# Window attention of one layer: scores and value mix as 64x64 matmuls for each head

**Trace summary.** One profiled execution on the slowest core, in us unless ns is written; L12 is line 12 of the kernel. 1 busy time (PEld: TensorE's weight loads), 2 busy tenths in 40 slices (PEclk: granted clock), 3 DMA queues, 4 the chain that ended last, 5 costly groups with the idle time before them and its releaser, 6 DMA issues.

```text
span 6283.7 us, 242999 instructions
## 1 busy us (share of the span) xinstructions
PE 5867.6 (93%) x99786; PEld 5069.4 (81%) x99786; DVE 5932.0 (94%) x12727; ACT 5982.4 (95%) x12538; POOL 4456.5 (71%) x5041
## 2 busy tenths in 40 slices
PE   5999999999999999999999999999999999999998
PEld 4888778888788887888877888778888788887787
DVE  8999999999999999999999999999999999999998
ACT  6999999999999999999999999999999999999998
POOL 6777777777777777777777777777767767677776
PEclk9999999999999999999999999999999999999999
DMA  1101111011110011110111101111001111011110
GB/s 48 43 3 43 43 44 43 4 42 43 44 43 23 23 43 44 43 44 2 43 44 43 44 3 43 44 43 44 20 26 44 43 44 43 3 43 43 44 43 23
DMA packets 20750, 226.24 MB, mean 36 GB/s; under 512 B 2272, under 2 KB 2656, under 8 KB 2912
## 3 DMA queue, kind: packets, MB, share of 16 engines
q1 hardware_dynamic: 18720, 208.74, 8.3%
q10 hardware_dynamic: 832, 0.86, 0.0%
HBM read 106.84 MB, written 102.76 MB: 33 GB/s over the span
## 4 chain that ended last, share of the span: by engine, by line
PE 50%; ACT 39%; issue 8%; DVE 2%; DMA 0%; ACTq 0%; POOL 0%; DVEq 0%; POOLq 0%
ACT v_hi L508 11%; ACT p_hi L456 7%; ACT q_hi L456 6%; PE ps_s L338 6%; PE ps_s L339 6%; PE ps_s L340 6%; ACT pt L456 4%; PE ps_v L338 3%; PE ps_v L339 3%; PE ps_v L340 3%; ACT exps L498 3%; PE ps_t L394 3%; PE ps_q L338 3%; PE ps_q L339 3%; PE ps_q L340 3%
## 5 line engine op out<-in xcount | busy, mean ns | idle before, releaser
L622 DVE SCALAR_TENSOR_TENSOR v_lo<-ps_v,v_hi 64x256 f16<-64x256 f32 x4108 | 1725.3, 420 | 94.3 <-ACT v_hi L508 52.6
L508 ACT ACTIVATE v_hi<-ps_v 64x256 f16<-64x256 f32 x4108 | 1555.4, 379 | 92.9 <-PE ps_o L340 27.3
L735 POOL TENSOR_TENSOR xn_lo<-xt,xn_hi 128x392 f16<-128x392 f32 x1047 | 933.7, 913 | 934.8 <-ACT xn_hi L456 933.2
L338 PE MATMUL ps_s<-k_hi,q_hi 128*128 128x49 f16 x8192 | 1502.9, 230 | 34.9 <-DVE shifted L595 34.6
L339 PE MATMUL ps_s<-k_lo,q_hi 128*128 128x49 f16 x8192 | 1513.3, 231 | 0.0
L340 PE MATMUL ps_s<-k_hi,q_lo 128*128 128x49 f16 x8192 | 1513.3, 231 | 0.0
L338 PE MATMUL ps_v<-w_hi,xn_hi 128*128 128x128 f16 x8216 | 1427.6, 219 | 8.7 <-DVE v_lo L622 8.7
L340 PE MATMUL ps_v<-w_hi,xn_lo 128*128 128x128 f16 x8216 | 1428.6, 219 | 5.4 <-issue 5.2
L339 PE MATMUL ps_v<-w_lo,xn_hi 128*128 128x128 f16 x8216 | 1427.7, 219 | 0.0
L743 POOL TENSOR_TENSOR probs<-exps,rsum 128x392 f32<-128x392 f32 x1026 | 866.2, 844 | 534.1 <-DVE rsum L605 502.6
L456 ACT ACTIVATE p_hi<-probs 64x392 f16<-64x392 f32 x2054 | 1094.5, 533 | 12.0
(11 more groups left out here) (78 smaller groups left out, 16508.9 us busy)
## 6 DMA issues: line engine op xcount, KB each, us to landing
img<-x_dram SPq DMA_DIRECT2D x66, 1568.0 KB, 8.9
out_dram<-img SPq DMA_DIRECT2D x64, 1568.0 KB, 5.9
w_f<-qk_wt_dram ACTq DMA_DIRECT2D x1, 512.0 KB, 11.5
w_f<-v_wt_dram ACTq DMA_DIRECT2D x1, 256.0 KB, 18.9
group_mean<-grp_dram ACTq DMA_DIRECT2D x1, 64.0 KB, 18.5
select<-sel_dram ACTq DMA_DIRECT2D x1, 12.2 KB, 18.3
```

Of the source, the lines that this page charges most:

```text
L338: mm(o, stat[0], mov[0], start=first, stop=False)
L508: f = nc.scalar.activation(v_hi[64 * h:64 * h + 64, g % 2, odd::2, DH * h:DH * h + DH], src[:, :, DH * h:DH * h + DH], ACT.Relu)
L622: f = V.scalar_tensor_tensor(v_lo[at_h], src[:, :, DH * h:DH * h + DH], 0.0, v_hi[at_h], ALU.max, ALU.subtract)
L735: G.tensor_tensor(out=slotted(xn_lo[:, kind, t, :], r * NW * SLOT), in0=by_window(xt[:, n % XT_BUFFERS, :]), in1=slotted(xn_hi[:, kind, t, ...
```

**Old kernel.**

| | us |
|---|---|
| median time of 2 runs | 6286.16 (6286.13 to 6286.2) |
| span of the profiled execution | 6283.7 |
| TensorE matmul busy | 5867.6 (93%) |
| TensorE weight load busy | 5069.4 (81%) |
| VectorE busy | 5932.0 (94%) |
| ScalarE busy | 5982.4 (95%) |
| GpSimd busy | 4456.5 (71%) |
| mean granted TensorE clock | 0.998 |

**Task.**

```
x = x + attention(_gn(x))
qk = einsum('bchw,oc->bohw', x, qk_w); v = relu(einsum('bchw,oc->bohw', x, v_w))
attn = softmax(einsum('bhnd,bhmd->bhnm', q, k) * SCALE)      # HEADS 4, DH 64, N 49
o = einsum('bhnm,bhmd->bhnd', attn, v)
out = merge_r(win_attn(part_r(qk), part_r(v))) + merge_c(win_attn(part_c(qk), part_c(v)))
```

**Change tried.** Each window's scores and mix are computed as six matmuls on 64x64 stationary blocks instead of three on 128x128: for each of the three products first head 0 (partitions 0 to 63 of the operands and of PSUM), then head 1 (partitions 64 to 127). The two heads lie in opposite quarters of the array. The buffers, their zeros and all other stages stay as they are. Ahead of the scores and ahead of the mix of each step one weight load of a 128x128 block is added, whose weights no matmul uses (`settle`).

```diff
@@ -224,8 +224,8 @@
         def in_rows(bank, dilated, w):
 
             if dilated:
-                return view(bank[:, :], w, [[SIDE, WS], [NW, WS]])
-            return view(bank[:, :], WS * w, [[SIDE, WS], [1, WS]])
+                return view(bank, w, [[SIDE, WS], [NW, WS]])
+            return view(bank, WS * w, [[SIDE, WS], [1, WS]])
 
         def rows(a, dilated, r):
 
@@ -339,6 +339,10 @@
                 mm(o, stat[0], mov[1], start=False, stop=False)
                 return mm(o, stat[1], mov[0], start=False, stop=last)
 
+            def settle():
+
+                nc.tensor.ldweights(w_hi[:, 0, 0:P], tile_position=(0, 0))
+
             def project(bank, dil, r, hp, col):
                 for c in range(TILES):
                     w = slice(col + P * hp, col + P * hp + P)
@@ -381,9 +385,17 @@
                 if not dil:
                     pe.wait_ge(s_klo, at.keys(g))
                 pe.wait_ge(s_shift, at.step(g - 1))
+                settle()
                 for w in range(NW):
-                    f = three(ps_s[:, w * TOK:w * TOK + TOK], (q_hi[:, g % 2, w, :], q_lo[:, g % 2, w, :]),
-                              [tokens(a[:, hp, :], dil, r, w) for a in (k_hi, k_lo)], True, True)
+                    heads = []
+                    for h in range(2):
+                        o = slice(64 * h, 64 * h + 64)
+                        khi, klo = [tokens(a[o, hp, :], dil, r, w) for a in (k_hi, k_lo)]
+                        qhi, qlo = [a[o, g % 2, w, 64 * h:64 * h + 64] for a in (q_hi, q_lo)]
+                        heads.append((ps_s[o, w * TOK:w * TOK + TOK], ((qhi, khi), (qhi, klo), (qlo, khi))))
+                    for n in range(3):
+                        for o, terms in heads:
+                            f = mm(o, *terms[n], start=n == 0, stop=n == 2)
                 f.then_inc(s_scores, 1)
 
             def turn(at, g):
@@ -411,10 +423,18 @@
                 pe.wait_ge(s_add, at.step(g - 1))
                 pe.wait_ge(s_pt, at.step(g))
                 pe.wait_ge(s_vlo, at.step(g))
+                settle()
                 for w in range(NW):
                     t = slice(w * TOK, w * TOK + TOK)
-                    f = three(in_rows(ps_o, dil, w), (v_hi[:, g % 2, w, :], v_lo[:, g % 2, w, :]),
-                              (pt[:, g % 2, 0, t], pt[:, g % 2, 1, t]), True, True)
+                    heads = []
+                    for h in range(2):
+                        o = slice(64 * h, 64 * h + 64)
+                        phi, plo = [pt[o, g % 2, k, t] for k in range(2)]
+                        vhi, vlo = [a[o, g % 2, w, 64 * h:64 * h + 64] for a in (v_hi, v_lo)]
+                        heads.append((in_rows(ps_o[o, :], dil, w), ((vhi, phi), (vhi, plo), (vlo, phi))))
+                    for n in range(3):
+                        for o, terms in heads:
+                            f = mm(o, *terms[n], start=n == 0, stop=n == 2)
                 f.then_inc(s_mix, 1)
 
             def step(at, g, span=None):
```

**Effect.** The edit cost 5.8% of the run time.

| | before | after |
|---|---|---|
| median time, us | 6286.16 | 6649.05 (6647.62 to 6650.47, 2 runs) |
| ratio to before, 95% interval | | 1.0578 (1.0552 to 1.0603) |
| span of the profiled execution, us | 6283.7 | 6645.8 |
| mean granted TensorE clock | 0.998 | 0.984 |

The changed kernel is slower by 363 us. That is the forecast direction and inside the forecast range, but little more than a third of the forecast 964 us.

The account below looks back on a forecast made before the run. ScalarE was taken to bound plain steps, TensorE dilated ones. Plain 1.33 + 0.5 - 0.66 = 1.17 us and dilated 0.81 us, times 512 each, gave about 1000 us more, 7290; predicted 7250 us, range 6450 to 8350.

Parts of the forecast that it names:

- one term of the sum: Both kinds of step: each matmul issue costs 28 ns whatever the tile, so a pair of heads costs 56 ns.
- 0.66 us of rest for TensorE: Plain step, last scores to next projection: 0.69 us against 28 ns, so 0.66 us of slack, subtracted from the added cost.
- the price of a switch: Each change of form waits for part of a 0.19 us matmul in flight: 0.12 us, 0.5 us a step for four.
- a way to end near 6320 us: Pair costs one issue, form changes vanish in slack, nearly vanish in dilated steps; within 2% got 0.14.
- a pair of heads as two issues: Scores and mix: heads side by side cost 56 ns a pair, or the stream's own time where longer.
- 1.33 us: Plain step, scores and mix: 48 more issues at 28 ns add 1.33 us, before slack.
- 0.31 us: Dilated step, mix: from about 43 ns each to 56 ns, adding 0.31 us.
- 1.17 us of a plain step: Plain step total: 1.33 for issues plus 0.5 for form changes less 0.66 of slack, times 512.
- 0.81 of a dilated one: Dilated step total: 0.31 us for the mix plus 0.5 us for four form changes, times 512.
- let the dilated scores stay at 92 ns: Dilated scores: 92 ns each, above 56, so unchanged if heads run side by side; one after the other would double them.

**Why the prediction was right in its direction and wrong in its size.**

The forecast was 7250 us (6450 to 8350); measured were 6649.05, 363 us more than before and not 964. The range held the time. The direction and its ground held; one term of the sum was far too large, and two effects were not in it: TensorE running out of instructions during the image transfers, and the falls of its clock.

**Main cause, shown.** The change makes TensorE switch between its 128x128 and its 64x64 form four times a step, and each switch leaves about 0.1 us: 91 and 93 ns into the 64x64 form, 108 and 109 ns out of it. With these four switches alone in the kernel before, by one small 64x64 matmul ahead of each of the two stages, the time rose by 249 us to 6535.88 (ratio 1.0393, 1.0376 to 1.0410); by an estimate from 28 ns each, some 30 us of this are those small matmuls themselves. The extra weight loads alone cost nothing (6289.16 us, ratio 1.0003). In the full change the switches are 0.40 us of each step (91, 93, 108 and 109 ns). An image has 16 plain steps, 0 to 15, and 16 dilated ones, 16 to 31. The dilated steps, in which TensorE was already busy without a rest, take 0.42 us more each (steps 21 to 28: 6.44 where it was 6.03); times 512 that is 215 of the 363 us, 205 of them the switches. The Trainium skill, page "TensorEngine Tiling (Array Packing)", section "Key Properties", says that a change of the tiling mode, and not only of the tile, drains TensorE; the gaps here agree, and put a price of about 0.1 us on it.

**Right: what bounded the kernel before, and TensorE's rest in the plain steps.** The prediction said that ScalarE sets the pace of the plain steps, with 0.66 us of rest for TensorE in each, that TensorE sets that of the dilated ones, and that there was little to win. From step 8 to 12 of an image a plain step takes 5.74 us where it took 5.80. In it the four switches (0.38 us) and the pairs of heads (0.24 us) have just filled TensorE's rest: from the last scores to the query projection it was 0.50 us in the median, and is 0.12; from the values to the scores it was 0.39, and is 0.15. TensorE now works without a pause there too and sets the pace, while ScalarE is busy 23.44 of 24 us. The 0.66 us were read in one step ahead of the projection alone, and the rest is about as large only with the part ahead of the scores. That rest and cost met so closely, 0.06 us apart, is luck. With the 64x64 form in the plain steps alone the loss was 79 us, with it in the dilated ones alone 227.

**Nearly right: the price of a switch.** 0.12 us was estimated from the 0.19 us of a matmul in flight, 0.10 us were measured; for four switches 0.5 us stood in the sum where 0.40 were measured. The prediction also named a way to end near 6320 us, in which a pair costs one issue and the switches vanish. Its first half came true; in the dilated steps the switches did not vanish.

**Wrong: a pair of heads as two issues.** The step that failed is this one: "I take this as a cost of each issue, whatever the tile", 28 ns, so a pair of heads would cost 56 ns. The traces show a pair at 33 ns (0.755 us over 23 distances in the plain scores, 0.638 before), 5 ns more than one 128x128 matmul. The second head begins 3 to 4 ns after the first, and the next pair 28 to 29 ns after that. So the 28 ns are not paid by each issue: two matmuls in opposite quarters of the array share them. What in the array takes the 28 ns is not shown. Instead of 1.33 us the two stages of a plain step add 0.24 us, and instead of 0.31 us the dilated mix adds 0.03 us. This is most of the overestimate: it made 1.17 us of a plain step, where nothing is lost in the steady ones, and 0.81 of a dilated one, where it is 0.42. With the 5 ns in its place the same sum gives 0.08 and 0.53 us, 312 us in all where it gave about 1000. The Trainium skill, page "TensorE: Matmul & The Clock Gate", part "Packing small matmuls", gives about 4 ns for each further tile of a pack; the 3 to 4 ns between the two heads' starts agree.

**Right, and it kept the loss small: strided streams overlap as well.** The prediction let the dilated scores stay at 92 ns if the heads run side by side. Read with a stride of their keys, they take 92 ns a matmul before and 92 ns a pair after, where plain ones take 28 and 33. Had the heads run one after the other, 2.2 us a step more would have been due to them.

**Not in the sum: TensorE runs dry while images are transferred.** Cutting the image transfers to one row of 56 left the kernel before where it was (6279.63 us, ratio 0.9994) but brought the changed one to 6540.25, so that the loss went from 363 to 261 us: 102 us of it need the transfers. The trace shows TensorE stopping for 2.7 us inside a run of matmuls without any semaphore to wait for, while the DMA engines are full, and the granted clock falling to half after it. TensorE waits there for its instructions: the program has 343,645 of them where it had 242,999, and their queue carries 1218 packets where it carried 832. In each of the 27 places where TensorE starts nothing for over 2 us, all in the plain steps 6 and 7 of an image, it goes on 1.2 to 1.6 us after such a packet has landed, and this packet set out later in TensorE's work than with the transfers cut. With the four switches alone (849 packets) these steps lost nothing. Why the packets set out late is argued from the full DMA engines, not shown.

**Left over: some 46 us** (363 less 215 less 102). With the transfers cut in both kernels, losses of about this size stay in three places: about 22 us in the last step of every second image, at the loop's end (10.76 us where it took 8.98, less the 0.42 of any dilated step, 16 times); about 24 us in the third dilated step of each image, step 18 (7.30 us where it took 6.02, less 0.52, 32 times), where the granted clock is at half for 1.7 us; and 0.1 us more than 0.42 in each of the first five dilated steps, 16 us, in which the mix is still that of plain steps. Plain steps win some 10 us back. None of the three was tried by itself, and what makes the clock fall at that place was not settled.

**What to carry to other kernels.**

Small matmuls in opposite quarters of the array run side by side at nearly the price of one (33 ns against 28 here), so packing them is worth something only if it takes away matmuls: block-diagonal 128x128 ones that are already packed give nothing back. What packing costs is each change of form, about 0.1 us that a TensorE without rest pays in full and one with enough rest pays not at all, so count the changes in a round; putting stages of one form next to each other should save some of them, which was not tried here. And a TensorE program that grows by half, as this one did (149,082 matmuls for 99,786), can run out of instructions where transfers fill the DMA engines.

**What the runs showed of the hardware that was not expected.**

- A pair of 64x64 matmuls with their weight loads costs 33 ns, a single 128x128 one 28 ns. The single 64x64 weight load is no shorter than the 128x128 one: 117 ns against 106 in the scores.
- The granted clock fell to half at the start of the dilated steps though matmuls were in flight all the time before. The stretches before, in and after the fall in the changed kernel (the clock is the third number from the end):

```profile
3246.00:3250.00 4.00, 4.00 (x88) 3.83 (x88) 3.39 (x9) 3.87 (x10) 2.51 (x4) 1.00 0.02 4
3250.00:3254.00 4.00, 4.00 (x77) 3.01 (x74) 2.55 (x8) 2.47 (x6) 1.79 (x2) 0.60 0.02 4
3254.00:3258.00 4.00, 4.00 (x78) 3.84 (x75) 2.52 (x6) 3.38 (x7) 2.73 (x4) 0.97 0.00 0
```

TensorE has matmuls in flight for 4.00 of 4.00 us ahead of the fall. In step 18 of an image, the third dilated one, the clock was low for 1.0 us in the mean of the first images of a pair and 2.2 us of the second; with the 64x64 form in the dilated steps alone 1.2 us in both, with the four switches alone 0.2, with the form in the plain steps alone not at all. So it goes with the dilated stages in 64x64 form; why is open.

- TensorE's instructions come by DMA too, in packets of 16 KB, one in about 5.4 us (median) here. Where they came late it stood still for 2.0 to 2.9 us at a time without a semaphore to wait for.
- A weight load that no matmul uses cost nothing measurable even in steps where TensorE never rests (2 a step, 2048 in all, ratio 1.0003).
